# Audio tower, one core: another order of the small tile work on VectorE and GpSimd between the products of a recurrence

## The chip, the cores and the metric

The kernel runs on one core of a Trainium2 chip. A core has TensorE (matrix products, results into PSUM), VectorE, ScalarE, GpSimd (no access to PSUM) and SyncE, which here issues all DMAs. Each engine works through a queue of its own in program order and waits on semaphores where it needs another's result. The profile calls them PE (and PEld for weight loads), DVE, ACT, POOL and SP. The metric is the device time of one execution in microseconds; lower is better.

## What is computed

An audio signal of 64 rows is cut into 158 frames, transformed, passed through a self-referential fast-weight attention and then through a mixture of experts. The part that matters here is the attention, for each frame and head, over 64 steps:

```python
h = _layernorm(frames_transformed)
normed = _layernorm(h) * ln_gamma + ln_beta
q, k, v, rk, rv, beta, rbeta = split(normed @ W_slow.T)
q, k, rk = softmax(q), softmax(k), softmax(rk)
beta, rbeta = sigmoid(beta), sigmoid(rbeta)
_, z = scan(fw_step, W0, (q, k, v, beta))         # linear, solved per tile by matrix products
def rec_step(carry, inp):                         # not linear: one step after the other
    R, h = carry
    zt, kt, vt, bt = inp
    qh = softmax(h)
    v_old = einsum('bhij,bhj->bhi', R, kt)
    R = R + (bt * (vt - v_old))[..., :, None] * kt[..., None, :]
    h = zt + einsum('bhij,bhj->bhi', R, qh)
    return (R, h), h
```

The second scan is kept as a sum over earlier steps: the state of step t is z plus, over all rows s up to t, a value row U[s] times the score K[s] . softmax(h). So step t costs work that grows with t.

## The kernel before

**Tiles.** 160 frames (158 and two of padding) go in 80 tiles of two. For each tile, `tiles_and_recurrence` transforms the frames, normalises them twice (`norm1`, `norm2`), projects them, takes three softmaxes, forms the Gram matrices of the keys, solves the first scan with powers of a 64 x 64 matrix (rounds of products on TensorE, copied out of PSUM by ScalarE) and writes rk, U and z to DRAM. The body for tile i does the powers of tile i, the projections and softmaxes of tile i+1 (`rest`), and the frames and layer norms of tile i+2 (`ln`).

**The recurrence.** Sixteen tiles make a pair of groups (g = 0 and 1), whose 64 steps run beside the next 16 tiles. So the first 16 tiles run alone, then four chains of 64 steps run beside 16 tiles each, and a fifth beside the feed-forward stage. Below, a chain's tiles are counted from 0 to 15. One step for one group is: key products K[0..t] * expo (`prod<-K,expo`, L193), scores as their sums (L212, VectorE), value products (`prod<-U,scores`, L199; a sixth of the rows and the z row on ScalarE, L258 and L260), the state as a sum over the rows (`sums`, L226) and its maximum (L230, VectorE), and the exponential (L270 and L273, ScalarE), which the next step's key products need. From step 8 on both products are GpSimd's; in steps 0 to 7, which fill tile 0 of a chain, they are VectorE's. GpSimd does the two groups in turn: key products of both, then value products of both.

**What sets the order.** The order is written out by hand. In the body of each engine, `recur(x, k, a, b)` issues those parts of the recurrence that fall between the fractions a and b of tile k; between such calls stand the tile's own operations. Where a part falls depends on k, because later steps are dearer and fewer of them go beside a tile (nine in tile 1, two in tile 15).

**The operations touched.** On VectorE: `sums(rest, n)`, a row sum (L818) and its reciprocal (L821) for each of the three softmaxes, which wait for ScalarE's exponential (L954); `scale_values` (L811), which TensorE's Gram matrices wait for; `norm1_stats` (L762 to L767), the variance of the frames; `norm1` (L775 to L781), which needs the first root and gives the second variance; `norm2` (L787), which needs the second root; and `mask_causal_grams` (L841). On GpSimd: `normalise(rest, n)` (L1107), expd times the reciprocal, for the three softmaxes, and `rstd_of(ln, n)` (L1100), the two roots. TensorE turns the three normalised softmaxes (L555), ScalarE copies the turned keys out (`copy_turned`, L962) at fraction 0.62 of its own order, and the last round of products (L977 and L984 are its first copies) waits for them.

Of the kernel before, what the change touches and what calls it, by code (L numbers as in the profile page):

```python
# [71 lines left out]
def beside_tile(k, f, until):  # L72

    return [] if k is None else parts_in(position(k, f), position(k, until))
# [223 lines left out]
def tiles_and_recurrence(nc, recurrence, frames_d, mdct_d, wslow_d, gamma_d, beta_d, masks_d, res_d, rk_d, u_d, z_d):  # L298
# [6 lines left out]
    with ExitStack() as ctx:  # L305
# [454 lines left out]
        def _(dve):  # L760
# [8 lines left out]
            def norm1_stats(j):  # L769
                dve.wait_ge(mdct_full, j + 1)  # L770
                norm_stats(j, 0, ab[1][:, 0:IN])
# [18 lines left out]
            def rates(j):  # L790
                dve.wait_ge(bexp1_ok, j + 1)
                dve.reciprocal(rate[:], bexp1[:]).then_inc(rate_ok, 1)

            def shift(j, n):
                src = ab[(2, 0, 1)[n]][:, 0:HD].rearrange("p (h d) -> p h d", h=H)
                dve.wait_ge(proj_full, 6 * j + (2, 3, 4)[n])
                dve.tensor_reduce(rowmax[:, n, :], src, AX_X, ALU.max).then_inc(rowmax_ok, 1)
                dve.wait_ge(rowmax_ok, 3 * j + n + 1)
                if not (isinstance(j, int) and j == 0):
                    dve.wait_ge(soft_ok, 3 * (j - 1) + n + 1)  # L800
                dve.tensor_tensor(expd[:, n, :].rearrange("p (h d) -> p h d", h=H), src,
                                  rowmax[:, n, :].unsqueeze(2).to_broadcast([P, H, D]), ALU.subtract)\
                    .then_inc(shifted_ok, 1)

            def scale_values(j, n):
                dve.wait_ge(proj_full, 6 * j + 5 + n)
                if n == 0:
                    dve.wait_ge(rate_ok, j + 1)
                    if not (isinstance(j, int) and j == 0):
                        dve.wait_ge(x_full, 12 * j - 10)  # L810
                dve.tensor_tensor(values[:, n, :].rearrange("p (h d) -> p h d", h=H),  # L811
                                  ab[(2, 0)[n]][:, 0:HD].rearrange("p (h d) -> p h d", h=H),
                                  rate[:, n * H:(n + 1) * H].unsqueeze(2).to_broadcast([P, H, D]), ALU.mult)\
                    .then_inc(values_ok, 1)

            def sums(j, n):
                dve.wait_ge(exp_ok, 3 * j + n + 1)
                dve.tensor_reduce(rowsum[:, n, :], expd[:, n, :].rearrange("p (h d) -> p h d", h=H), AX_X, ALU.add)\  # L818
                    .then_inc(rowsum_ok, 1)
                dve.wait_ge(rowsum_ok, 3 * j + n + 1)  # L820
                dve.reciprocal(rowinv[:, n, :], rowsum[:, n, :]).then_inc(rowinv_ok, 1)  # L821
# [14 lines left out]
            def mask_causal_grams(j, odd):  # L836

                dve.wait_ge(gram_full, 6 * j + 4 + odd + 1)
                if not (isinstance(j, int) and j == 0):
                    dve.wait_ge(ring_full, OWN_USES * j)  # L840
                dve.tensor_tensor(AT[:].rearrange("p (n b) c -> p b n c", b=2)[:, odd, :, :],  # L841
                                  ab[(2, 0)[odd]][:, 0:H // 2 * S].rearrange("p (n c) -> p n c", c=S),
                                  mask_causal.unsqueeze(1).to_broadcast([P, H // 2, S]), ALU.mult)\
                    .then_inc(masked_ok, 1)

            def recur(x, k, f, until):

                recurrence.on_dve(dve, x, beside_tile(k, f, until))
# [21 lines left out]
            def body(i, rest, ln, x, k):  # L870

                recur(x, k, 0.00, 0.12)
                if rest is not None:
                    rates(rest)
                recur(x, k, 0.12, 0.14)
                if rest is not None:
                    shift(rest, 0)
                recur(x, k, 0.14, 0.18)
                if rest is not None:
                    shift(rest, 1)  # L880
                recur(x, k, 0.18, 0.32)
                if rest is not None:
                    shift(rest, 2)
                recur(x, k, 0.32, 0.36)
                if rest is not None:
                    scale_values(rest, 0)
                recur(x, k, 0.36, 0.40)
                if rest is not None:
                    sums(rest, 0)
                recur(x, k, 0.40, 0.42)  # L890
                if rest is not None:
                    sums(rest, 1)
                recur(x, k, 0.42, 0.46)
                if rest is not None:
                    sums(rest, 2)
                recur(x, k, 0.46, 0.52)
                if rest is not None:
                    scale_values(rest, 1)
                recur(x, k, 0.52, 0.54)
                if ln is not None:  # L900
                    norm1_stats(ln)
                recur(x, k, 0.54, 0.58)
                if ln is not None:
                    norm1(ln)
                recur(x, k, 0.58, 0.60)
                mask_causal_grams(i, 0)
                recur(x, k, 0.60, 0.62)
                if ln is not None:
                    norm2(ln)
                recur(x, k, 0.62, 0.68)  # L910
                mask_causal_grams(i, 1)
                recur(x, k, 0.68, 0.86)
                if rest is not None:
                    mask_strict_grams(rest, 0)
                recur(x, k, 0.86, 0.88)
                if rest is not None:
                    mask_strict_grams(rest, 1)
                recur(x, k, 0.88, 0.92)
                if rest is not None:
                    mask_strict_grams(rest, 2)  # L920
                recur(x, k, 0.92, 0.95)
                if rest is not None:
                    mask_strict_grams(rest, 3)
                recur(x, k, 0.95, 1.00)

            schedule(dve, prologue, body, lambda x: None)

        @block.scalar
# [167 lines left out]
        @block.gpsimd  # L1096
        def _(pool):
            def rstd_of(j, n):
                pool.wait_ge(vareps_ok, 2 * j + n + 1)
                pool.tensor_tensor(rstd[:, n:n + 1], vareps[:, n:n + 1], minus_half[:], ALU.pow).then_inc(rstd_ok, 1)  # L1100

            def normalise(j, n):
                if n == 0 and not (isinstance(j, int) and j == 0):
                    pool.wait_ge(turned_ok, 3 * j)
                    pool.wait_ge(rk_out, 32 * j)
                pool.wait_ge(rowinv_ok, 3 * j + n + 1)
                pool.tensor_tensor(soft[:, n, :].rearrange("p (h d) -> p h d", h=H),  # L1107
                                   expd[:, n, :].rearrange("p (h d) -> p h d", h=H),
                                   rowinv[:, n, :].unsqueeze(2).to_broadcast([P, H, D]), ALU.mult)\
                    .then_inc(soft_ok, 1)  # L1110

            def recur(x, k, f, until):

                recurrence.on_pool(pool, x, beside_tile(k, f, until))

            def prologue():
                pool.wait_ge(half_set, 1)
                rstd_of(0, 0)
                rstd_of(0, 1)
                for n in range(3):  # L1120
                    normalise(0, n)
                rstd_of(1, 0)
                rstd_of(1, 1)

            def body(i, rest, ln, x, k):
                recur(x, k, 0.00, 0.42)
                if rest is not None:
                    normalise(rest, 0)
                recur(x, k, 0.42, 0.46)
                if rest is not None:  # L1130
                    normalise(rest, 1)
                recur(x, k, 0.46, 0.50)
                if rest is not None:
                    normalise(rest, 2)
                recur(x, k, 0.50, 0.56)
                if ln is not None:
                    rstd_of(ln, 0)
                recur(x, k, 0.56, 0.60)
                if ln is not None:
                    rstd_of(ln, 1)  # L1140
                recur(x, k, 0.60, 1.00)

            schedule(pool, prologue, body, lambda x: None)


# [538 lines left out]
```

## Time and profile before

| | us |
|---|---|
| median of three runs | 8328.26 (8320.73 to 8330.7) |
| profiled execution, its own time | 8330.32 |
| span of that execution in the profile | 8328.5 |
| GpSimd busy | 5326.8 |
| VectorE busy | 4962.5 |
| TensorE busy (matmul) | 5874.8 |
| ScalarE busy | 4421.4 |

The span is what the profile's times refer to; the execution's own time has 1.8 us more around it. The rows from the trace, further below, are one line for a group of instructions or for a stretch; a time in brackets is how long the engine sat idle before the instruction, and behind the arrow is what it waited for. Idle time of an engine that isn't the bound costs nothing.

### The profile page before, as it was taken

How to read it: one execution, taken by the hardware profiler on the slowest of the kernel's cores; microseconds unless marked ns; L12 is line 12 of the kernel's file. 1: busy time of each engine (PE TensorE's matmuls, PEld its weight loads, DVE VectorE, ACT ScalarE, POOL GpSimd, SP SyncE). 2: the span in 40 equal slices, each digit the busy share in tenths (PEclk: the TensorE clock that was granted, in tenths of full speed). 3: DMA queues.
4: the chain of work that ended last, by engine and by line, in shares of the span. 5: the costliest groups of instructions: out<-in, count | busy, mean ns of one | idle time of the engine just before them, and what ended most of it. 6: DMA issues, size and time to landing. Idle time of an engine off the chain costs nothing. (4 is left out here: it accounts for less than half of the span.)

```text
span 8328.5 us, 247014 instructions
## 1 busy us (share of the span) xinstructions
PE 5874.8 (71%) x100720; PEld 5072.0 (61%) x100720; DVE 4962.5 (60%) x8175; ACT 4421.4 (53%) x11994; POOL 5326.8 (64%) x1564
## 2 busy tenths in 40 slices
PE   8998766656766666666666666665566666699999
PEld 7777655555655555555555555554455555588888
DVE  3233767766667666667666667665566777722222
ACT  4444655544555444555544555544776665544444
POOL 1000789987789987689987689987467877600000
PEclk9999888778888777888877788777777777799999
DMA  1112100002100002100001100001100000000000
GB/s 29 25 23 82 22 16 19 17 15 77 24 16 18 18 15 64 36 16 18 18 15 50 45 21 18 15 17 49 72 12 15 10 15 10 12 17 18 19 16 13
DMA packets 417695, 213.50 MB, mean 26 GB/s; under 512 B 346762, under 2 KB 406164, under 8 KB 412436
## 3 DMA queue, kind: packets, MB, share of 16 engines
q1 hardware_dynamic: 416660, 198.56, 9.8%
q8 instruction: 789, 12.93, 0.7%
q14 instruction: 246, 2.02, 0.1%
HBM read 104.18 MB, written 94.31 MB: 24 GB/s over the span
## 5 line engine op out<-in xcount | busy, mean ns | idle before, releaser
L193 POOL TENSOR_TENSOR prod<-K,expo 128x576 f32<-128x576 f32 (+43 forms) x560 | 2866.1, 5135 | 604.3 <-ACT expo L273 602.5
L199 POOL TENSOR_TENSOR prod<-U,scores 128x512 f32<-128x512 f32 (+40 forms) x560 | 2128.6, 3865 | 125.5 <-DVE scores L212 125.5
L212 DVE TENSOR_REDUCE scores<-prod 128x1 f32<-128x64 f32 (+46 forms) x640 | 1478.6, 2317 | 1022.3 <-POOL prod L193 1021.9
L226 DVE TENSOR_REDUCE sums<-prod 128x64 f32<-128x128 f32 (+46 forms) x640 | 1523.7, 2381 | 481.1 <-POOL prod L199 266.5
L1396 PE MATMUL ffn_up<-ffn_x2T,ffn_w 128*128 128x256 f32 x3200 | 893.6, 421 | 379.7 <-ACT ffn_hid L1450 379.6
L623 PE MATMUL xps<-X,PQ 64*64 64x64 f32 x20480 | 930.5, 238 | 295.2 <-ACT PQ L977 266.6
L623 PEld LDWEIGHTS xps<-X,PQ 64*64 64x64 f32 x20480 | 819.7, 152 | 399.6 <-issue 399.0
L650 PE MATMUL ring<-PQ 64*64 64x64 f32 x20480 | 924.0, 232 | 193.5 <-ACT kqT L962 182.3
L1450 ACT ACTIVATE ffn_hid<-ffn_up,ffn_b 128x256 f32<-128x256 f32 x1600 | 692.8, 473 | 658.4 <-PE ffn_up L1396 649.6
L258 ACT ACTIVATE prod<-U,scores 128x64 f32<-128x64 f32 x3170 | 853.0, 403 | 329.6 <-DVE scores L212 328.8
L1407 PEld LDWEIGHTS ffn_dn<-ffn_w,ffn_hid 128*128 128x128 f32 x6400 | 906.2, 220 | 104.5 <-ACT ffn_hid L1450 50.6
L1407 PE MATMUL ffn_dn<-ffn_w,ffn_hid 128*128 128x128 f32 x6400 | 910.8, 303 | 63.2 <-ACT ffn_hid L1450 46.6
L646 PE MATMUL ring<-PQ 64*64 64x64 f32 x15360 | 665.2, 225 | 404.9 <-ACT PQ L973 393.7
L650 PEld LDWEIGHTS ring<-PQ 64*64 64x64 f32 x20480 | 812.5, 148 | 202.5 <-issue 202.4
L1396 PEld LDWEIGHTS ffn_up<-ffn_x2T,ffn_w 128*128 128x128 f32 x3200 | 594.8, 207 | 542.8 <-ACT ffn_hid L1450 474.8
L1107 POOL TENSOR_TENSOR soft<-expd,rowinv 128x512 f32<-128x512 f32 x240 | 247.4, 1047 | 918.3 <-DVE rowinv L821 917.8
L646 PEld LDWEIGHTS ring<-PQ 64*64 64x64 f32 x15360 | 573.1, 139 | 423.3 <-issue 421.9
L270 ACT ACTIVATE shift<-minus_max,einv 128x1 f32<-128x1 f32 x630 | 184.9, 294 | 1048.9 <-DVE minus_max L230 1047.9
L973 ACT COPY PQ<-ring 128x512 f32<-128x512 f32 x960 | 548.1, 585 | 280.5 <-PE ring L650 280.3
L1471 POOL TENSOR_TENSOR ffn_rstd<-ffn_vareps,ffn_minus_half 128x2 f32<-128x2 f32 x40 | 27.7, 692 | 1023.9 <-DVE ffn_vareps L1501 1023.0
L984 ACT COPY X<-xps 128x512 f32<-128x512 f32 x960 | 559.5, 585 | 177.0 <-PE xps L623 171.6
L1525 DVE SCALAR_TENSOR_TENSOR ffn_acc<-ffn_dn,ffn_cw,ffn_acc 128x128 f32<-128x128 f32 x800 | 242.2, 343 | 688.1 <-PE ffn_dn L1407 687.6
(116 smaller groups left out, 8420.1 us busy)
## 6 DMA issues: line engine op xcount, KB each, us to landing
rk_scratch<-soft SPq DMA_DIRECT2D x160, 128.0 KB, 2.6
u_scratch<-X SPq DMA_DIRECT2D x160, 128.0 KB, 2.7
z_scratch<-zrow SPq DMA_DIRECT2D x160, 128.0 KB, 2.8
ffn_hs<-h_scratch SPq DMA_DIRECT2D x160, 128.0 KB, 2.8
K<-rk_scratch SPq DMA_DIRECT2D x10, 1792.0 KB, 19.4
U<-u_scratch SPq DMA_DIRECT2D x10, 1792.0 KB, 23.5
Z<-z_scratch SPq DMA_DIRECT2D x10, 1792.0 KB, 27.0
frames<-in_frames SPq DMA_DIRECT2D x80, 96.0 KB, 2.8
```

Source lines behind the costliest of these rows:

```text
L193: eng.tensor_tensor(self.prod[g][:, 0:n, :], self.K[g][:, 0:n, :], self.expo[g][:].unsqueeze(1).to_broadcast([P, n, D]), ALU.mult).then_in ...
L199: eng.tensor_tensor(self.value_rows(g, t, m, n), self.U[g][:, m:n, :], self.scores[g][:, m:n].unsqueeze(2).to_broadcast([P, n - m, D]), AL ...
L212: dve.tensor_reduce(self.scores[g][:, 0:n], self.prod[g][:, 0:n, :], AX_X, ALU.add).then_inc(self.score_ok[g], 1)
L226: dve.tensor_reduce(self.sums[g][:, t % 2, :], self.value_rows(g, t, 0, n + 1).rearrange("p s d -> p d s"), AX_X, ALU.add).then_inc(self.s ...
L258: act.activation(self.value_rows(g, t, row, row + 1).rearrange("p s d -> p (s d)"), self.U[g][:, row, :], ACT.Identity, scale=self.scores[ ...
L623: return pe.matmul(xps[u // 2][w, h, :], Q[u][w, n, :], rhs, start=False, stop=last, skip_group_check=True)
L646: pe.matmul(bank[w, n * S:(n + 1) * S], Q[u][w, n, :], PW[u][w, n, :], start=True, stop=True)
L650: sq = pe.matmul(bank[w, (4 + n) * S:(5 + n) * S], PW[u][w, n, :], Q[u][w, n, :], start=True, stop=True)
L984: act.copy(X[s][:], xps[s][:]).then_inc(x_ok, 1)
L1396: pe.matmul(up[slot][:, 0:T], w1[:, e, f * P:(f + 1) * P], x2T[par][:], start=True, stop=True)\
L1407: last = pe.matmul(dn[e % 2][:, k * IN:(k + 1) * IN], hid[e % 2][:, f, k * P:(k + 1) * P], w2[:, e, f, :], start=(f == 0), stop=(f == FC - 1))
L1450: act.activation(hid[e % 2][:, f, :], up[n % 3][:, 0:T], ACT.Gelu, bias=b1[:, n:n + 1])\
```

## The change

The instructions are the same; their order on VectorE and GpSimd is another. On VectorE the row sums stand earlier (0.34, 0.36 and 0.38 instead of 0.40, 0.42 and 0.46), `scale_values(rest, 1)` and the statistics earlier (0.46 and 0.50 instead of 0.52 and 0.54), `norm1` later (0.62 instead of 0.58) and behind the first mask, and `norm2` later (0.78 instead of 0.62). On GpSimd the three normalisations stand later (0.49, 0.53 and 0.58 instead of 0.42, 0.46 and 0.50), the first root at 0.56 as before but now ahead of the third normalisation, and the second root at 0.70 instead of 0.60.

```diff
 VectorE
-                recur(x, k, 0.32, 0.36)
+                recur(x, k, 0.32, 0.34)
+                if rest is not None:
+                    sums(rest, 0)
+                recur(x, k, 0.34, 0.36)
                 if rest is not None:
                     scale_values(rest, 0)
-                recur(x, k, 0.36, 0.40)
-                if rest is not None:
-                    sums(rest, 0)
-                recur(x, k, 0.40, 0.42)
+                recur(x, k, 0.36, 0.38)
                 if rest is not None:
                     sums(rest, 1)
+                recur(x, k, 0.38, 0.42)
+                if rest is not None:
+                    sums(rest, 2)
...
 GpSimd
-                recur(x, k, 0.00, 0.42)
+                recur(x, k, 0.00, 0.49)
                 if rest is not None:
                     normalise(rest, 0)
...
```

GpSimd in tile 13 of the last chain beside tiles, steps 57 to 59 (128x3712 is the key product of step 57, 128x3776 that of step 58). Before:

```order
L193 TENSOR_TENSOR prod<-K,expo 128x3712 x2
L199 TENSOR_TENSOR prod<-U,scores 128x49x64 x2
L1107 TENSOR_TENSOR soft<-expd,rowinv 128x512
L193 TENSOR_TENSOR prod<-K,expo 128x3776
L1107 TENSOR_TENSOR soft<-expd,rowinv 128x512
L193 TENSOR_TENSOR prod<-K,expo 128x3776
L1107 TENSOR_TENSOR soft<-expd,rowinv 128x512
L1100 TENSOR_TENSOR rstd<-vareps,minus_half 128x1 x2
L199 TENSOR_TENSOR prod<-U,scores 128x50x64 x2
```

and with the change:

```order
L193 TENSOR_TENSOR prod<-K,expo 128x3712 x2
L199 TENSOR_TENSOR prod<-U,scores 128x49x64 x2
L193 TENSOR_TENSOR prod<-K,expo 128x3776 x2
L1107 TENSOR_TENSOR soft<-expd,rowinv 128x512 x2
L1100 TENSOR_TENSOR rstd<-vareps,minus_half 128x1
L1107 TENSOR_TENSOR soft<-expd,rowinv 128x512
L199 TENSOR_TENSOR prod<-U,scores 128x50x64 x2
L1100 TENSOR_TENSOR rstd<-vareps,minus_half 128x1
L193 TENSOR_TENSOR prod<-K,expo 128x3840 x2
```

The first normalisation has gone behind both key products of step 58, and a normalisation and both value products now stand between the two roots.

VectorE at the same place. Before:

```order
L226 TENSOR_REDUCE sums<-prod 128x64
L230 TENSOR_REDUCE minus_max<-sums 128x1
L811 TENSOR_TENSOR values<-ab,rate 128x512
L818 TENSOR_REDUCE rowsum<-expd 128x8
L821 RECIPROCAL rowinv<-rowsum 128x8
L818 TENSOR_REDUCE rowsum<-expd 128x8
L821 RECIPROCAL rowinv<-rowsum 128x8
L818 TENSOR_REDUCE rowsum<-expd 128x8
L821 RECIPROCAL rowinv<-rowsum 128x8
L212 TENSOR_REDUCE scores<-prod 128x59
```

and with the change:

```order
L818 TENSOR_REDUCE rowsum<-expd 128x8
L821 RECIPROCAL rowinv<-rowsum 128x8
L226 TENSOR_REDUCE sums<-prod 128x64
L230 TENSOR_REDUCE minus_max<-sums 128x1
L811 TENSOR_TENSOR values<-ab,rate 128x512
L818 TENSOR_REDUCE rowsum<-expd 128x8
L821 RECIPROCAL rowinv<-rowsum 128x8
L818 TENSOR_REDUCE rowsum<-expd 128x8
L821 RECIPROCAL rowinv<-rowsum 128x8
L811 TENSOR_TENSOR values<-ab,rate 128x512
L212 TENSOR_REDUCE scores<-prod 128x59
```

The first row sum has gone ahead of the second group's state of step 57, and the second `values` ahead of the scores of step 58.

GpSimd in tile 6 (128x2432 is the key product of step 37, 128x2496 that of step 38). Before:

```order
L199 TENSOR_TENSOR prod<-U,scores 128x32x64
L1107 TENSOR_TENSOR soft<-expd,rowinv 128x512 x2
L193 TENSOR_TENSOR prod<-K,expo 128x2496
L1100 TENSOR_TENSOR rstd<-vareps,minus_half 128x1
L193 TENSOR_TENSOR prod<-K,expo 128x2496
L1100 TENSOR_TENSOR rstd<-vareps,minus_half 128x1
L199 TENSOR_TENSOR prod<-U,scores 128x33x64 x2
```

and with the change:

```order
L1100 TENSOR_TENSOR rstd<-vareps,minus_half 128x1
L193 TENSOR_TENSOR prod<-K,expo 128x2496
L1107 TENSOR_TENSOR soft<-expd,rowinv 128x512
L199 TENSOR_TENSOR prod<-U,scores 128x33x64
L1100 TENSOR_TENSOR rstd<-vareps,minus_half 128x1
L199 TENSOR_TENSOR prod<-U,scores 128x33x64
```

Here the third normalisation, which stood ahead of both key products of step 38, now stands behind both.

## Rows read from the trace of the kernel before

**Rows 1.** The page, part 1: busy time of each engine.
```profile
PE 5874.8 (71%) x100720; PEld 5072.0 (61%) x100720; DVE 4962.5 (60%) x8175; ACT 4421.4 (53%) x11994; POOL 5326.8 (64%) x1564
```
**Rows 2.** Busy time of one stretch: start:end, length, engines, granted clock, DMA.
```profile
769.00:5794.00 5025.00, 3305.47 (x72106) 2829.95 (x72103) 3422.98 (x4842) 2619.31 (x7958) 4229.89 (x1210) 0.81 0.11 28
```
**Rows 3.** GpSimd's waits, tiles 1 to 15, second chain: us, times, longest.
```profile
POOL prod L193 <- ACT expo L273: 76.4, 33, 22.7
POOL soft L1107 <- DVE rowinv L821: 38.1, 11, 6.0
POOL rstd L1100 <- DVE vareps L767: 25.8, 11, 4.2
```
**Rows 4.** The same for tiles 1 to 15 of the fourth chain.
```profile
POOL soft L1107 <- DVE rowinv L821: 35.1, 10, 6.0
POOL rstd L1100 <- DVE vareps L767: 20.9, 9, 4.1
```
**Rows 5.** GpSimd in order of time, tile 13, second chain: start, us, instruction.
```profile
3088.33 1.04 POOL L1107 TENSOR_TENSOR soft<-expd,rowinv 128x512 f32<-128x512 f32 x1 [6.03 <-DVE rowinv L821]
...
3106.57 1.06 POOL L1107 TENSOR_TENSOR soft<-expd,rowinv 128x512 f32<-128x512 f32 x1
...
3112.28 0.55 POOL L1100 TENSOR_TENSOR rstd<-vareps,minus_half 128x1 f32<-128x1 f32 x1 [4.15 <-DVE vareps L767]
```
**Rows 6.** VectorE in order of time, the same tile.
```profile
3082.36 4.08 DVE L226 TENSOR_REDUCE sums<-prod 128x64 f32<-128x3776 f32 x1
...
3087.34 0.68 DVE L818 TENSOR_REDUCE rowsum<-expd 128x8 f32<-128x512 f32 x1
...
3106.66 4.09 DVE L212 TENSOR_REDUCE scores<-prod 128x59 f32<-128x3776 f32 x1 [3.71 <-POOL prod L193]
```
**Rows 7.** GpSimd in order of time, tiles 3, 5, 6, 7, 15, second chain.
```profile
2312.12 1.04 POOL L1107 TENSOR_TENSOR soft<-expd,rowinv 128x512 f32<-128x512 f32 x1 [4.15 <-DVE rowinv L821]
...
2468.62 2.05 POOL L1107 TENSOR_TENSOR soft<-expd,rowinv 128x512 f32<-128x512 f32 x2 [3.14 <-DVE rowinv L821]
...
2562.48 8.48 POOL L199 TENSOR_TENSOR prod<-U,scores 128x2112 f32<-128x2112 f32 x2
...
2615.35 1.04 POOL L1107 TENSOR_TENSOR soft<-expd,rowinv 128x512 f32<-128x512 f32 x1 [4.96 <-DVE rowinv L821]
...
3256.40 3.05 POOL L1107 TENSOR_TENSOR soft<-expd,rowinv 128x512 f32<-128x512 f32 x3 [3.37 <-DVE rowinv L821]
```
**Rows 8.** ScalarE, tiles 3, 5, 7, 15: the exponential's accumulator read, its end.
```profile
2311.18 0.19 ACT L273 ACTIVATION_READ_ACCUMULATOR expo<-sums,shift,einv 128x1 f32 x1
...
2468.42 0.19 ACT L273 ACTIVATION_READ_ACCUMULATOR expo<-sums,shift,einv 128x1 f32 x1
...
2611.95 0.19 ACT L273 ACTIVATION_READ_ACCUMULATOR expo<-sums,shift,einv 128x1 f32 x1
...
3256.20 0.19 ACT L273 ACTIVATION_READ_ACCUMULATOR expo<-sums,shift,einv 128x1 f32 x1
```
**Rows 9.** ScalarE in order of time, tile 6, and the last key copy of tile 13.
```profile
2556.12 0.59 ACT L962 COPY rkT<-ring 128x512 f32<-128x512 f32 x1 [0.23 <-PE ring L555]
...
2558.67 0.59 ACT L984 COPY X<-xps 128x512 f32<-128x512 f32 x1 [0.26 <-PE xps L623]
2560.92 1.61 ACT L258 ACTIVATE prod<-U,scores 128x64 f32<-128x64 f32 x6 [1.67 <-DVE scores L212]
...
3108.90 0.59 ACT L962 COPY rkT<-ring 128x512 f32<-128x512 f32 x1 [2.90 <-PE ring L555]
```
**Rows 10.** VectorE in order of time, tile 6: the state of step 38.
```profile
2566.85 2.82 DVE L226 TENSOR_REDUCE sums<-prod 128x64 f32<-128x2560 f32 x1 [0.94 <-POOL prod L199]
```
**Rows 11.** By line: count, ns min/median/max of one, first and last start.
```profile
L775 DVE TENSOR_SCALAR x<-ab,meanvar,rstd x80: 385/410/413, 12.0 to 5623.7; 128x128 f32<-128x128 f32 x80
L1506 DVE TENSOR_SCALAR ffn_x<-ffn_acc,ffn_meanvar,ffn_rstd x80: 334/341/8855, 5828.0 to 8272.3; 128x128 f32<-128x128 f32 x80
```
**Rows 12.** ScalarE's longest wait, tiles 1 to 15 of the second chain.
```profile
ACT shift L270 <- DVE minus_max L230: 223.0, 99, 10.6
```

More of the change, by code:

```diff
@@ L883, in body @@
                     shift(rest, 2)
-                recur(x, k, 0.32, 0.36)
+                recur(x, k, 0.32, 0.34)
+                if rest is not None:
+                    sums(rest, 0)
+                recur(x, k, 0.34, 0.36)
                 if rest is not None:
                     scale_values(rest, 0)
-                recur(x, k, 0.36, 0.40)
-                if rest is not None:
-                    sums(rest, 0)
-                recur(x, k, 0.40, 0.42)
+                recur(x, k, 0.36, 0.38)
                 if rest is not None:
                     sums(rest, 1)
+                recur(x, k, 0.38, 0.42)
+                if rest is not None:
+                    sums(rest, 2)
                 recur(x, k, 0.42, 0.46)
                 if rest is not None:
-                    sums(rest, 2)
-                recur(x, k, 0.46, 0.52)
-                if rest is not None:
                     scale_values(rest, 1)
-                recur(x, k, 0.52, 0.54)
+                recur(x, k, 0.46, 0.50)
                 if ln is not None:
                     norm1_stats(ln)
-                recur(x, k, 0.54, 0.58)
+                recur(x, k, 0.50, 0.58)
+                mask_causal_grams(i, 0)
+                recur(x, k, 0.58, 0.62)
                 if ln is not None:
                     norm1(ln)
-                recur(x, k, 0.58, 0.60)
-                mask_causal_grams(i, 0)
-                recur(x, k, 0.60, 0.62)
+                recur(x, k, 0.62, 0.68)
+                mask_causal_grams(i, 1)
+                recur(x, k, 0.68, 0.78)
                 if ln is not None:
                     norm2(ln)
-                recur(x, k, 0.62, 0.68)
-                mask_causal_grams(i, 1)
-                recur(x, k, 0.68, 0.86)
+                recur(x, k, 0.78, 0.86)
                 if rest is not None:
@@ L1125, in body @@
             def body(i, rest, ln, x, k):
-                recur(x, k, 0.00, 0.42)
+                recur(x, k, 0.00, 0.49)
                 if rest is not None:
                     normalise(rest, 0)
-                recur(x, k, 0.42, 0.46)
+                recur(x, k, 0.49, 0.53)
                 if rest is not None:
                     normalise(rest, 1)
-                recur(x, k, 0.46, 0.50)
+                recur(x, k, 0.53, 0.56)
+                if ln is not None:
+                    rstd_of(ln, 0)
+                recur(x, k, 0.56, 0.58)
                 if rest is not None:
                     normalise(rest, 2)
[L1135 to L1138, printed above, removed]
+                recur(x, k, 0.58, 0.70)
                 if ln is not None:
                     rstd_of(ln, 1)
-                recur(x, k, 0.60, 1.00)
+                recur(x, k, 0.70, 1.00)
             schedule(pool, prologue, body, lambda x: None)
```

## The prediction

> **What bounds the kernel now.** I start with the shares of busy time: GpSimd 5326.8 us of 8328.5, VectorE 4962.5, TensorE 71% [rows 1]. No engine is busy throughout, so the stage has to be found first. The busy time by stretch does that: in 5025 us, from 769 to 5794, the 64 tiles run that have a recurrence chain beside them, 16 tiles to a chain. There GpSimd is busy 4229.9 us (84%), VectorE 3423.0, TensorE 3305.5, ScalarE 2619.3, TensorE's granted clock is 0.81 [rows 2]. The chain of waits on the page is no help, since most of what it names is feed-forward work, past the stage that is changed.
>
> Then I read whom GpSimd waits for. In tiles 1 to 15 of the second chain (counted from 0) it sits idle 76.4 us for ScalarE's exponentials, 38.1 us for VectorE's row sums and 25.8 us for VectorE's variances [rows 3]. The first is part of the recurrence's own loop (product, sum, exponential, next product). The other two are waits of small tile work, a 1 us normalisation or a 0.55 us root, that stand in GpSimd's queue ahead of its products. The other chains give the same figures: the fourth has 35.1 and 20.9 [rows 4], a little less because the last tiles have no successor to prepare; the two that are not shown have 38.2 with 25.8, and 38.2 with 23.3. All four together: 149.6 us for row sums and 95.8 us for variances, **245.4 us**, 2.9% of the run. That is the most these waits can give. Tile 0 of each chain also waits, but there GpSimd has no products at all (steps 0 to 7 run on VectorE), so its idle time costs nothing.
>
> **Why these waits exist.** Tile 13 shows both. The first normalisation idles 6.03 us, until 3088.33 [rows 5], because VectorE does the sum of step 57 of the second half of the chains (4.08 us from 3082.36) and then `values` ahead of the row sums, which begin at 3087.34 [rows 6]. The exponentials were ready long before. The second root idles 4.15 us, until 3112.28 [rows 5], right behind the first: between the two roots VectorE must do norm1, and it stands in its queue behind the scores at 3106.66, which take 4.09 us [rows 6]. So GpSimd waits for a VectorE queue that is itself held up by a long reduction. Both kinds have a definite cure: put the normalisation behind one or two more products, and put one or two products between the roots.
>
> **The change, part by part.** No instruction of any engine is added or taken out, no DMA changes, and TensorE's and ScalarE's programs stay the same. What moves are three sum pairs (0.68 + 0.20 us each), two `values` (0.68), two mask products (0.42), norm1 and its statistics (some 1.6 and 0.9 us) on VectorE, and three 1.04 us normalisations and two 0.55 us roots on GpSimd. Their own time is paid before and after alike. What can change is idle time alone, so I go through the 15 tiles and ask of each wait whether something else is late next.
>
> *Waits that go whole.* In tile 13 the new order has the products of step 58 at once, then two normalisations, a root, the third normalisation. All three row sums are then ahead of step 58's scores; the first root needs statistics that come 1 us after the first scores of that step, with a product of 8.2 us running; the second root stands behind the two value products, some 12 us. The two waits, 6.0 and 4.2 us, are gone, and the product that moves forward finds its exponential ready, as it did under the wait. The same holds, by the order of the rows, for tiles 12 and 14, for tiles 2, 4, 8 and 9, and for most of tile 11.
>
> *Waits that come back under another name.* Where a normalisation stood ahead of a key product, that product must now find its exponential. GpSimd was free at the start of the row less its idle time; ScalarE's accumulator read tells when the exponential was there [rows 7, 8]. Tile 3: free at 2307.97, exponential at 2311.37, so 3.4 us of 4.15 stay. Tile 5: free at 2465.48, there at 2468.61: 3.1 of 3.14 stay. Tile 7: free at 2610.39, there at 2612.14: 1.8 of 4.96 stay. Tile 15: free at 3253.03, now with two normalisations (2.0 us) as filling, there at 3256.39: 1.3 of 3.37 stay. Together 9.6 us per chain. In tiles 3, 5 and 15 the exponential is late since ScalarE takes the third exp of the tile first, which waits for VectorE's third shift; that is not changed. The row sum that now stands ahead of the state's sum falls into VectorE's wait for ScalarE there.
>
> *A new wait.* ScalarE copies the three transposed keys before it goes on with the recurrence. In tile 13 its last copy ends 1.9 us after the third normalisation (1.06 us from 3106.57 [rows 5]; 0.59 us from 3108.90 [rows 9]). In tile 6 the third normalisation moves from before the products of step 38 to behind both. ScalarE's rows for the first value rows of step 38 come behind these copies: the copy of `rkT` begins at 2556.12, the two copies after it end at 2559.26, 2.6 us after its end [rows 9], and then the rows and the z row take about 1.9 us (1.61 for the rows [rows 9]). So the sum of step 38 can begin 1.9 + 2.6 + 1.9 = 6.3 us after the third normalisation; it takes 2.82 us [rows 10], the maximum and the exponential about 1.2, and the key product of step 39 can begin after 10.3 us. GpSimd has 8.48 us of value products [rows 7] and a 0.55 us root to do in that time, less overlap, some 8.8. A new wait of 1.5 us. Tile 11 has the same form with longer products: about 1 us. In tiles 5, 7, 10 and 13 the same copies are also late, but the recurrence rows they hold up are needed later than they end.
>
> *Nothing either way.* The first 16 tiles have no products on GpSimd and run at TensorE's and ScalarE's pace; the moved normalisation waits for the first root there, but well before TensorE turns the keys. Tile 0 and tile 1 of a chain: under 1 us each way. The feed-forward stage has its own code, unchanged.
>
> **The sum.** Per chain 9.6 us stay, 1.5 + 1 are new, and I add 0.2 for rounding: 12.3. Four chains: 245.4 - 49.2 = **196 us** of idle time gone from GpSimd's queue. It is on the path in tiles 2 to 15, since GpSimd has no other idle time there than the exponentials', so it goes to the end one for one. The profiled execution took 8330.3 us, which makes 8134; the median of before is 2.1 us under it, so I put **8132 us**, 2.4% less. Bounds: if all 245 go and nothing comes back, 8083. If every key product moved forward found its exponential as late as in tile 3 (four fifths of the wait stays), the row sums would give 0.2 x 150 = 30 us and the roots 96, less 10 for the new waits: 116, 8212.
>
> **A rule against it.** norm1 begins with a `tensor_scalar`, which ran mostly while GpSimd waited for the root. It will now run beside products of 4 to 9 us nearly everywhere. The rows show 385 to 413 ns for all 80 of them, the one of tile 6 among them, which ran beside a product; the similar line of the feed-forward takes 341 ns in the median and 8855 at most [rows 11]. So one of the two kinds is blocked by GpSimd and the other isn't. The Trainium skill, page "SBUF — State Buffer", section "Who interferes with whom", says that a `tensor_scalar` can enter a mode that takes the port pair shared with GpSimd, and then the second to start blocks for the whole instruction. Taken at its word for norm1, it would wait half a product, about 4 us; norm1 stands ahead of a state's sum in five or six tiles, 4 x 6 x 4 = 96 us given back, 8228. The row of 80 decides against it: norm1 reads PSUM, the feed-forward line reads SBUF.
>
> **The rivals.**
> *Exponentials late nearly everywhere.* The waits move to the key products, by the mechanism of tiles 3 and 5, in tiles 7 to 15 also. For it: 76.4 us of this wait in a chain now [rows 3], and row sums now stand ahead of sums of the state. Against: in tile 13, with 10.2 us the largest part of a chain's 63.9, GpSimd would be free at 3082.30, and VectorE had by then done the first half's sum of step 57, since it began the second half's at 3082.36 [rows 5, 6]. 8165 to 8212; the blocked norm1 (8228) goes with it. Chance 0.13.
> *All of it goes.* 8083 to 8095, when ScalarE has more room in tiles 3 and 5 than I see. 0.05.
> *Slower: the third normalisation becomes the tile's own bound.* It now comes later by something between 2.6 us of small work (tile 13) and a pair of products (8.5 us in tile 6 for the value pair [rows 7]), and TensorE's turned keys, the last powers, and all of ScalarE's later copies follow from it. If that path had no slack, each tile would end some 5.5 us later: 60 x 5.5 - 196 = 134 us more than before, 8464. It decides from 3.3 us a tile on (196 / 60). Against it: ScalarE waits 223.0 us for the maxima of the recurrence in these 15 tiles [rows 12], 15 us a tile, so it has time to do its copies later. 0.05.
> *Nothing comes of it*, since VectorE rather than GpSimd sets the pace of a step: 8312 to 8345. VectorE is idle a third of the stage [rows 2], which speaks against it. 0.03.
>
> **Chances.** Forecast (8100 to 8165) 0.74. The range must leave out two in ten at most; it takes the forecast, the whole gain, and most of the first rival: 8085 to 8205. A difference of 0.2% (17 us) is about what a measurement can tell from none. Faster 0.92, the same 0.03, slower 0.05.
>
> **What would show it.** In the changed kernel's profile, in the same tiles of a chain: row sums' waits of GpSimd at most 3 us in tiles 1 to 15 of a chain, roots' under 3, and the wait for exponentials up from 76 to about 90 in a chain, with new entries of 3 us in tiles 3 and 5. GpSimd busy about the same 4230 us in a stretch that is about 4830 long. A chain, now 1256 us long (5025 / 4), should take about 1207. I am wrong if the wait for exponentials rises by more than 30 us in a chain (first rival), or if ScalarE's waits for TensorE grow by several us a tile (the slower one).

## The result, and the profile after

The changed kernel takes **8122.49 us** in the median of four runs (8114.81 to 8133.72), against 8329.48 (8320.73 to 8332.53) for the kernel before on the same chip: a ratio of 0.9754 [0.9737, 0.9771], 207 us less. The forecast was 8132 in a range of 8085 to 8205.

The profiled execution has a span of 8120.3 us. The page's part 1, busy time of each engine, of the changed kernel (before: [rows 1]):

```profile
PE 5886.5 (72%) x100720; PEld 5064.6 (62%) x100720; DVE 4961.0 (61%) x8175; ACT 4418.1 (54%) x11994; POOL 5320.5 (66%) x1564
```

Busy times and counts are those of before within 12 us, so what went is idle time. Busy time by stretch, the changed kernel: the stage of the four chains beside tiles, and what follows it (columns as in [rows 2]):

```profile
769.00:5586.00 4817.00, 3316.18 (x71957) 2819.29 (x71955) 3420.99 (x4839) 2613.80 (x7951) 4222.88 (x1209) 0.81 0.12 29
5586.00:8120.00 2534.00, 1879.05 (x11122) 1650.95 (x11117) 1303.71 (x2630) 1440.98 (x3325) 1025.11 (x264) 0.84 0.08 22
```

The stage has shrunk from 5025 us [rows 2] to 4817, that is 208. The rest is 2534 us long as it was before (8328 - 5794). All of the gain lies where it was looked for, and the granted clock of the stage is 0.81 in both.

GpSimd's waits in tiles 1 to 15 of the second chain of the changed kernel (us, times, longest), to be held against [rows 3]:

```profile
POOL prod L193 <- ACT expo L273: 86.6, 40, 19.6
```

The waits for row sums and for variances are gone, every one, and the wait for exponentials rose from 76.4 to 86.6. To weigh one against the other, the row of the variances has to be read again. Before, the window of [rows 3] began at 2098, inside a root that still belongs to tile 0, where an idle GpSimd costs nothing; without it the row is the second one here (GpSimd before; window from 2099):

```profile
2097.45 0.85 POOL L1100 TENSOR_TENSOR rstd<-vareps,minus_half 128x1 f32<-128x1 f32 x1 [2.55 <-DVE vareps L767]
POOL rstd L1100 <- DVE vareps L767: 23.3, 10, 4.2
```

The first chain has the same slip. So tiles 1 to 15 of the four chains had 149.6 us of waits for row sums and 90.7 for variances, 240.3 in all and not 245.4. On the whole page (part 5) the wait for exponentials went from 602.5 to 635.5 us, before and then with the change:

```profile
L193 POOL TENSOR_TENSOR prod<-K,expo 128x576 f32<-128x576 f32 (+43 forms) x560 | 2866.1, 5135 | 604.3 <-ACT expo L273 602.5
L193 POOL TENSOR_TENSOR prod<-K,expo 128x576 f32<-128x576 f32 (+43 forms) x560 | 2867.1, 5138 | 636.3 <-ACT expo L273 635.5
```

In the tiles of the four chains alone it went from 310.3 to 343.0 us. Even that hides a part: the wait ahead of a chain's first product, 22.7 us before and 19.6 now, is shorter because the last root of tile 0 comes later (it is 22.7 in the first experiment below, which leaves that root, and 19.6 in the second, which moves it). Between the first and the last product of a chain, summed over the four, the balance is this: 240.3 us of waits gone, 45.3 come back under the name of the exponentials (219.5 to 264.8), 4.7 us less busy time, 1.5 us of small gaps. That makes 201.2, and the four stretches shrank from 4673.2 to 4471.9 us. Of the other 7 us of the gain, 1.6 lie between the chains, and 5.2 ahead of the first: its first product starts at 859.8 us instead of 865.0. That start lies anywhere from 856.4 to 867.5 in the ten kernels profiled here, so these 5 us can't be put down to the change.

Tile 13 of the second chain, GpSimd in order of time (start, us, instruction), which answers to [rows 5]:

```profile
2995.01 16.40 POOL L193 TENSOR_TENSOR prod<-K,expo 128x3776 f32<-128x3776 f32 x2
3011.29 2.12 POOL L1107 TENSOR_TENSOR soft<-expd,rowinv 128x512 f32<-128x512 f32 x2
3013.29 0.62 POOL L1100 TENSOR_TENSOR rstd<-vareps,minus_half 128x1 f32<-128x1 f32 x1
3013.81 1.12 POOL L1107 TENSOR_TENSOR soft<-expd,rowinv 128x512 f32<-128x512 f32 x1
3014.81 11.97 POOL L199 TENSOR_TENSOR prod<-U,scores 128x3200 f32<-128x3200 f32 x2
3026.53 0.66 POOL L1100 TENSOR_TENSOR rstd<-vareps,minus_half 128x1 f32<-128x1 f32 x1
```

and VectorE in the same tile, which answers to [rows 6]:

```profile
2995.24 0.68 DVE L818 TENSOR_REDUCE rowsum<-expd 128x8 f32<-128x512 f32 x1
2996.07 4.07 DVE L226 TENSOR_REDUCE sums<-prod 128x64 f32<-128x3776 f32 x1
...
3003.30 4.09 DVE L212 TENSOR_REDUCE scores<-prod 128x59 f32<-128x3776 f32 x1
```

No bracket stands in GpSimd's rows: it works without a gap from 2995 to 3027. The first row sum is 16 us ahead of the first normalisation, where before it was 1.0 us ahead. GpSimd's time for this tile went from 86.0 to 75.9 us (mean of the four chains, from the end of the last product of a tile to that of the next), which is 10.1; the two waits of 6.03 and 4.15 us make 10.2.

### The profile page after: what moved, and what is told of

Read it like the earlier page. It is cut to its first block and busy times, and to the rows that moved or that the text cites. A ratio compares the mean times of both kernels' runs of the same rounds, so it can differ in the third digit from the quotient of the medians.

```text
span 8120.3 us, 247014 instructions
## 1 busy us (share of the span) xinstructions
PE 5886.5 (72%) x100720; PEld 5064.6 (62%) x100720; DVE 4961.0 (61%) x8175; ACT 4418.1 (54%) x11994; POOL 5320.5 (66%) x1564
## 3 DMA queue, kind: packets, MB, share of 16 engines
q1 hardware_dynamic: 416660, 198.56, 10.1%
## 5 line engine op out<-in xcount | busy, mean ns | idle before, releaser
L193 POOL TENSOR_TENSOR prod<-K,expo 128x576 f32<-128x576 f32 (+43 forms) x560 | 2867.1, 5138 | 636.3 <-ACT expo L273 635.5
```

Source lines behind the costliest of these rows:

```text
L193: eng.tensor_tensor(self.prod[g][:, 0:n, :], self.K[g][:, 0:n, :], self.expo[g][:].unsqueeze(1).to_broadcast([P, n, D]), ALU.mult).then_in ...
```

## The experiments

Each was timed beside the kernel before; savings are against its median in the same job, 8332.73 for the first four and 8334.27 for the others; it was 8329.48 beside the changed kernel, so a comparison of medians across these groups is good to some 5 us only. Ratios are to before, with the 95% interval.

**1 and 2: one kind of wait at a time.** The first puts row sums and normalisations as the change has them and leaves the statistics, `norm1`, `norm2` and the second root where they were, so that the roots have only the third normalisation between them. The second moves only the statistics, `norm1`, `norm2`, the masks and the second root.

```diff
 the change, with (e1_norms_only)
 VectorE: norm1_stats 0.54, norm1 0.58, mask 0 0.60, norm2 0.62
-                recur(x, k, 0.58, 0.70)
+                recur(x, k, 0.58, 0.60)
                 if ln is not None:
                     rstd_of(ln, 1)
 the change, with (e2_roots_only)
 VectorE: sums 0.40, 0.42, 0.46; scale_values 0.36, 0.52; norm1_stats 0.52
 GpSimd: normalise 0.42, 0.46, 0.50; rstd_of 0.56 and 0.70
```

> Of the change, the row sums forward on VectorE and the normalisations back on GpSimd; the roots at 0.56 and 0.60, and the statistics, norm1, norm2 and the masks as in the kernel before. Theory (the waits are an order of queues, and the two kinds are independent): GpSimd's waits for row sums in the four chains, 150 us before, are gone, and about a third of it comes back as waits for exponentials as in the changed kernel; of the 96 us for variances about 75 stay, since the third normalisation (1 us) now stands between the roots and fills a little. Some 120 us saved: 8210 us, ratio 0.984 to 0.988. Rival (only the two together free GpSimd, because another wait takes over at once): ratio over 0.993.

> Of the change, only the roots moved apart: second root at 0.70, norm1 behind the first mask, norm2 at 0.78, statistics at 0.52; row sums, values and normalisations as before. Theory: the waits for variances (96 us in the four chains) go and nothing else: ratio 0.988 to 0.989, some 8233 us; the waits for row sums stay at 150 us. What this run and the one with the norms alone save should add up to what the whole change saves, 207 us, within 20. Rival (the waits overlap or feed each other): the two savings add up to much more or much less.

Measured: 8186.49 us, 0.9828 [0.9812, 0.9844], and 8246.06 us, 0.9901 [0.9884, 0.9917]; savings of 146 and 87. GpSimd's waits in tiles 1 to 15 of the second chain, first of the one, then of the other:

```profile
POOL prod L193 <- ACT expo L273: 87.9, 41, 22.7
POOL rstd L1099 <- DVE vareps L767: 11.5, 10, 2.4
```

```profile
POOL prod L193 <- ACT expo L273: 73.7, 31, 19.6
POOL soft L1105 <- DVE rowinv L821: 38.1, 11, 6.0
POOL rstd L1098 <- DVE vareps L767: 3.1, 2, 2.4
```

Each cures its own kind, the second not quite: 12.3 us of variance waits are left in the four chains, and its ratio missed the 0.988 to 0.989 that were expected. The rise in the exponentials' wait comes with the normalisations (87.9), not with the roots (73.7), as the tile-by-tile working had it. The first saved more than was expected: the variance waits fell to 11.5 us of 23.3 instead of staying nearly whole, because a normalisation of 1 us between the two roots is itself a piece of cover: a wait was 2.3 us long on average (23.3 / 10) and is 1.15 now (11.5 / 10). In the four chains the first experiment takes away 46.0 of the 90.7 us that the second was meant to cure. That is why the two savings add up to 233 where the change gave 207. The difference of 26 is over the 20 that were allowed for, though each ratio is known to 13 us only.

**3 and 4: must both engines move?** A row sum can be made early on VectorE, or its reader put late on GpSimd. The third experiment has only VectorE's new order, with the normalisations at their old places; the fourth only GpSimd's, with the row sums and `values` at their old places.

```diff
 the change, with (e3_sums_forward)
-                recur(x, k, 0.00, 0.49)
+                recur(x, k, 0.00, 0.42)
                 if rest is not None:
                     normalise(rest, 0)
 (normalise 1 and 2 at 0.46 and 0.50, both roots as in the change)
 the change, with (e4_norms_back)
 VectorE: sums 0.40, 0.42, 0.46; scale_values 0.36, 0.52; norm1_stats 0.52
```

> The changed kernel with GpSimd's three normalisations back at 0.42, 0.46 and 0.50; VectorE as changed, roots as changed. Theory: a row sum that stands ahead of the long reduction is enough, GpSimd's normalisation need not move: waits for row sums under 15 us in the four chains, and the new wait of tile 6 (1.5 us a chain) is gone, because the third normalisation is early again: 8110 to 8130, ratio to before 0.974 to 0.976. Rival (the normalisation itself had to move back): the 150 us come back, ratio 0.985 or more.

> The changed kernel with VectorE's row sums and values at their old places (0.36 to 0.52; statistics at 0.52), GpSimd as changed. Theory: the normalisation that comes one or two products later finds its row sum even where that stands behind a long reduction: waits for row sums under 25 us in the four chains, ratio 0.974 to 0.979. Rival (the row sum has to move too): ratio 0.983 or more.

Measured: 8120.88 us, 0.9748 [0.9732, 0.9765], and 8142.21 us, 0.9773 [0.9757, 0.9789]. The same waits, of the third and then of the fourth:

```profile
POOL prod L193 <- ACT expo L273: 76.3, 33, 19.6
POOL soft L1106 <- DVE rowinv L821: 6.3, 5, 2.2
POOL rstd L1099 <- DVE vareps L767: 0.7, 1, 0.7
```

```profile
POOL prod L193 <- ACT expo L273: 83.3, 37, 19.6
POOL soft L1105 <- DVE rowinv L821: 3.4, 1, 3.4
POOL rstd L1098 <- DVE vareps L767: 2.4, 1, 2.4
```

Either move alone, beside the roots', brings almost everything; together they bring no more than the sums' alone. With the sums forward alone a chain keeps 6.3 us of row-sum waits (24.0 in the four, where under 15 were expected), but the exponentials' wait stays at 76.3, where the whole change has none and 86.6. In tiles 5, 7 and 15 the wait mostly changes its name: 2.2, 1.3 and 1.4 us for row sums in the third experiment, 3.2, 2.0 and 1.5 us more for exponentials with the whole change. In tile 6 it is new. GpSimd in tile 6, from the third normalisation past the second value product of step 38, in the changed kernel and in the third experiment:

```profile
2497.59 1.04 POOL L1107 TENSOR_TENSOR soft<-expd,rowinv 128x512 f32<-128x512 f32 x1
...
2503.26 4.30 POOL L199 TENSOR_TENSOR prod<-U,scores 128x2112 f32<-128x2112 f32 x1
...
2509.14 5.61 POOL L193 TENSOR_TENSOR prod<-K,expo 128x2560 f32<-128x2560 f32 x1 [1.57 <-ACT expo L273]
```

```profile
2508.16 11.19 POOL L193 TENSOR_TENSOR prod<-K,expo 128x2560 f32<-128x2560 f32 x2
```

(128x2560 is the key product of step 39, the one that was forecast to wait.) The new wait is there with the change, 1.57 us against 1.5 forecast, and is gone when the third normalisation stands ahead again. ScalarE in tile 6 of the changed kernel shows why it came:

```profile
2499.91 0.58 ACT L962 COPY rkT<-ring 128x512 f32<-128x512 f32 x1 [7.49 <-PE ring L555]
...
2502.67 0.58 ACT L984 COPY X<-xps 128x512 f32<-128x512 f32 x1 [0.48 <-PE xps L623]
2503.15 1.61 ACT L258 ACTIVATE prod<-U,scores 128x64 f32<-128x64 f32 x6
```

The key copy waits 7.49 us (0.23 before, [rows 9]) for the turn that follows the late normalisation, and the recurrence's rows stand behind it in ScalarE's queue. The copy ends 1.9 us after the normalisation, the last of the copies 2.8 us later, and the rows begin at once.

**5 to 7: the wait that is left.** What stays is GpSimd's wait for exponentials, and in tiles 3 and 5 it was put down to ScalarE taking the third exp of a tile first. In the changed kernel ScalarE waits, in tiles 1 to 15 of the second chain (us, times, longest):

```profile
ACT shift L270 <- DVE minus_max L230: 174.9, 97, 4.6
ACT expd L954 <- DVE expd L801: 114.5, 29, 9.1
```

The second row is tile work, an exponential that waits for VectorE's shift, with rows of the recurrence behind it. The fifth experiment puts the third exp behind the copy of X in the second round of powers, the sixth the first exp behind the copies of the first round, the seventh does both.

```diff
 ScalarE, the change with (e7_both_exps_later; 5 and 6 have one of the two)
-            def round_(i, level, x, k, f, until):
+            def round_(i, level, x, k, f, until, rows=(None, None)):
...
+                if rows[0] == 2 and rows[1] is not None:
+                    exp_rows(rows[1], 2)
...
+                if rows[0] == 0 and rows[1] is not None:
+                    exp_rows(rows[1], 0)
...
-                if rest is not None:
-                    exp_rows(rest, 0)
...
-                round_(i, 0, x, k, 0.140, 0.280)
+                round_(i, 0, x, k, 0.140, 0.280, (0, rest))
...
-                if rest is not None:
-                    exp_rows(rest, 2)
...
-                round_(i, 1, x, k, 0.320, 0.460)
+                round_(i, 1, x, k, 0.320, 0.460, (2, rest))
```

> The changed kernel; on ScalarE alone the third exponential of the softmaxes (expd) is taken after the first copy of X in round 1 instead of ahead of that round, so that ScalarE does the value rows of the step that runs there before it waits for VectorE's third shift. Theory (what stayed of the waits in tiles 3, 5, 7 and 15, 3.5 + 3.2 + 1.9 + 1.6 us a chain, is the third shift and exponential ahead of ScalarE's value rows): GpSimd's wait for exponentials falls in those tiles to 1.3, 1.5, 0.3 and 0.5 us, and a little in tile 2; about 8 us a chain, 8085 to 8100 us, ratio 0.970 to 0.973. Rival (that rest is the length of the loop sum, maximum, exponential itself): no change from the changed kernel, 0.975.

> The changed kernel; on ScalarE alone the first exponential of the softmaxes is taken after the third copy of powers in round 0 instead of ahead of that round. Theory (the 2 to 4 us waits for exponentials once in each of tiles 3 to 10, the same before and after the change, are ScalarE waiting for VectorE's first shift with its value rows queued behind): about 17 us a chain go, 8040 to 8070, ratio 0.965 to 0.969. Rival (they are the loop's own length): no change, 0.975.

> Both of these together on top of the changed kernel. Theory: the savings add up, about 100 us under the changed kernel: 8010 to 8040, ratio 0.961 to 0.965. Rival: the one only uncovers the other, ratio as the better of the two.

Measured: 8098.59 us, 0.9717 [0.9701, 0.9733]; 8052.92 us, 0.9664 [0.9648, 0.968]; and 8025.17 us, **0.963 [0.9614, 0.9646]**, the fastest version here. Under the changed kernel's median these are 24, 70 and 97 us (31, 75 and 103 by the ratios), so the two add up. GpSimd's wait for exponentials in the second chain, of the fifth, the sixth and the seventh:

```profile
POOL prod L193 <- ACT expo L273: 78.6, 39, 19.6
```

```profile
POOL prod L193 <- ACT expo L273: 65.9, 37, 19.6
```

```profile
POOL prod L193 <- ACT expo L273: 59.2, 34, 19.6
```

In the seventh, ScalarE's own wait for the shift, in the same tiles:

```profile
ACT expd L954 <- DVE expd L801: 20.6, 8, 4.5
```

From 114.5 to 20.6 us. Most of those microseconds cost nothing before; but 27.4 us of them a chain (86.6 - 59.2) had been handed on to GpSimd. The third exp explains less of tiles 3 and 5 than the prediction said. With it moved, the exponentials' wait in these tiles fell from 8.1 to 6.4 and from 5.2 to 4.2 us, half or less of the 3.6 and 2.9 that the change had added there; in tiles 7 and 15 it fell from 2.0 to 0.3 and from 2.3 to 0.8. Tile 8 shows the larger half, the first exp. GpSimd in the kernel before, with the change, and in the sixth experiment:

```profile
2688.02 6.29 POOL L193 TENSOR_TENSOR prod<-K,expo 128x2880 f32<-128x2880 f32 x1 [4.24 <-ACT expo L273]
```

```profile
2620.72 12.57 POOL L193 TENSOR_TENSOR prod<-K,expo 128x2880 f32<-128x2880 f32 x2 [4.24 <-ACT expo L273]
```

```profile
2591.94 12.54 POOL L193 TENSOR_TENSOR prod<-K,expo 128x2880 f32<-128x2880 f32 x2 [1.25 <-ACT expo L273]
```

The change left this wait alone to the hundredth, and moving the exp took 3 us of it.

**8: when does a late normalisation cost?** The slower rival was a third normalisation so late that the tile hangs on it. The experiment moves all three later still, the first root ahead of them.

```diff
 GpSimd, the change with (e8_norms_late)
-                recur(x, k, 0.00, 0.49)
+                recur(x, k, 0.00, 0.56)
+                if ln is not None:
+                    rstd_of(ln, 0)
                 if rest is not None:
                     normalise(rest, 0)
 (normalise 1 at 0.59, normalise 2 at 0.62, the second root at 0.70)
```

> The changed kernel with GpSimd's normalisations still later: 0.56 (behind the first root), 0.59 and 0.62. Theory (the tile's own path has slack; only where ScalarE's key copies stand ahead of the recurrence's work is a later third normalisation paid): new waits for exponentials of some 2 us in tiles 2, 4 and 5, 1 more in tile 6, and the end of tile 15 about 3 us later; 20 to 45 us more than the changed kernel, 8140 to 8170, ratio 0.977 to 0.981. Rival (the slower one of the prediction: the turned keys set the end of a tile): 2 us or more in each of the 60 tiles, over 8240, ratio over 0.989.

Measured: 8179.56 us, 0.9817 [0.9801, 0.9833], 57 us over the changed kernel's median. GpSimd's wait for exponentials in the second chain:

```profile
POOL prod L193 <- ACT expo L273: 96.3, 41, 19.6
```

9.7 us more, and not in every tile: in the second chain tile 2 takes 83.8 us instead of 79.6, tile 5 68.8 instead of 66.7, tile 4 79.7 instead of 77.9, tile 6 1.4 more and tile 15 2.0, while tiles 7 to 14 are as long as with the change to 0.3 us. Tile 2, GpSimd and then ScalarE:

```profile
2207.46 1.05 POOL L1107 TENSOR_TENSOR soft<-expd,rowinv 128x512 f32<-128x512 f32 x1
...
2211.21 6.31 POOL L193 TENSOR_TENSOR prod<-K,expo 128x1408 f32<-128x1408 f32 x2 [2.19 <-ACT expo L273]
```

```profile
2209.79 0.58 ACT L962 COPY rkT<-ring 128x512 f32<-128x512 f32 x1 [5.71 <-PE ring L555]
2210.27 0.30 ACT L270 ACTIVATE shift<-minus_max,einv 128x1 f32<-128x1 f32 x1
```

The recurrence's exponential starts in ScalarE's queue the moment the key copy is done. It is the mechanism of tile 6 again, now in tile 2, and by the times above in the other tiles with short products too. The new waits in the tiles add up to what was expected, 10 us a chain (384.3 us in the four chains against 343.0), with 4 us instead of 2 in tile 2 and less in tiles 4 and 15. The loss was larger than expected because of what lies outside the tiles. The two profiled executions differ by 48 us (8168.6 - 8120.3) and not by 57. Of these, 44.8 lie between the first and the last products of the chains, and 7.6 between one chain's last product and the next one's first (88.0, 88.0 and 85.6 us where the change has 85.3, 86.0 and 82.5); 3.4 us are won back ahead of the first chain, where the start scatters anyway. The expectation had no term for the stretch between the chains.

## Why the prediction was right, and by how much it was off

*Where the time is.* Right. The gain lies in the stage of the four chains, it is idle time of GpSimd, and it goes to the end one for one: 195 us of waits less, 201 us less between the products, 4.7 of them busy time. The stage is 4817 us long (forecast about 4830), a chain 1204 (1207), GpSimd's busy time 4223 (4230).

*Waits that go whole.* Right, in all tiles named; tile 13 gave its 10.2 us. The total was read 5.1 us too high, 245.4 for 240.3, since two of the four windows took in the last root of tile 0, of which the same text says that its waits cost nothing.

*Waits that come back.* Right in place and size. In the second chain the exponentials' wait rose by 3.6 us in tile 3 (forecast 3.4), 2.9 in tile 5 (3.1), 2.0 in tile 7 (1.8) and 1.6 in tile 15 (1.3). The reason given for tiles 3 and 5, the third exp ahead in ScalarE's queue, holds for a part of the wait only, as the fifth experiment shows; what makes up the rest there was not tested.

*The new wait.* Right in tile 6: 1.57 us for 1.5, and by the working's own steps, 1.9 + 2.8 + 1.8 us where 1.9 + 2.6 + 1.9 stood. Wrong in tile 11, where about 1 us was put down by likeness and not worked out: the wait there stayed at 2.8 us.

*The sum.* 196 us forecast, 207 measured (8329.48 - 8122.49). The forecast's own terms can be held against the trace: 240.3 us gone instead of 245.4, and 45.3 / 4 = 11.3 us a chain come back instead of 12.3, so 195.0 us of waits where 196.2 stood. Of the 12.3, the 1 us for tile 11 and the 0.2 for rounding did not come. What is over, 13 us between the two profiled executions, had no term in the sum: 4.7 us of busy time and 1.5 of small gaps in the chains, 1.6 between them, and the 5.2 ahead of the first chain, which scatter from kernel to kernel. So the 11 us by which the forecast was off are not the size of a wait that was misjudged. Tile 1 with the stretch ahead of it took 162.6 us for 162.8, as good as nothing, as forecast.

*The rule against it.* The `tensor_scalar` of `norm1` and the line that idled for the first root, in the changed kernel by line (count, ns min/median/max, first and last start; then the idle time ahead of it):

```profile
L775 DVE TENSOR_SCALAR x<-ab,meanvar,rstd x80: 391/402/412, 11.8 to 5423.4; 128x128 f32<-128x128 f32 x80
  POOL rstd L1100: 4.6, 18
L1506 DVE TENSOR_SCALAR ffn_x<-ffn_acc,ffn_meanvar,ffn_rstd x80: 333/341/8853, 5619.4 to 8064.1; 128x128 f32<-128x128 f32 x80
```

Before, `norm1` stood still 107.9 us in 56 places for the root, with GpSimd mostly idle beside it. Now it waits 4.6 us; 58 of the 80 begin while a product of GpSimd runs (23 before), and these take 391 to 404 ns. So the blocking that would have given 8228 isn't there for this line, which reads PSUM. The line of the feed-forward, which reads SBUF, still takes 8853 ns at most, and 23 of its 80 take over 1 us. The longest, GpSimd's row and then VectorE's:

```profile
7011.78 17.62 POOL L193 TENSOR_TENSOR prod<-K,expo 128x4096 f32<-128x4096 f32 x2 [1.15 <-ACT expo L273]
7019.83 9.65 DVE L1506 TENSOR_SCALAR ffn_x<-ffn_acc,ffn_meanvar,ffn_rstd 128x128 f32<-128x128 f32 x2
```

It ends at 7029.48, with the product's end at 7029.40. The two lines differ in more than this source, so that PSUM is the reason stays an inference.

*The rivals.* "Exponentials late nearly everywhere" needed a rise of over 30 us a chain; it was 10.2. "All of it goes" fell by the same 10.2. The slower one named its sign, ScalarE waiting longer for TensorE by several us a tile. ScalarE's rows for these waits, in tiles 1 to 15 of the second chain, before and then with the change:

```profile
ACT PQ L973 <- PE ring L650: 20.6, 17, 4.0
ACT kqT L962 <- PE ring L555: 9.8, 3, 9.1
ACT rkT L962 <- PE ring L555: 8.3, 5, 4.6
```

```profile
ACT PQ L973 <- PE ring L650: 23.0, 24, 4.7
ACT rkT L962 <- PE ring L555: 15.0, 7, 7.5
ACT kqT L962 <- PE ring L555: 14.7, 5, 6.4
```

Together they rose by 14 us, nearly all of it in the copies of the keys, and all of ScalarE's waits for TensorE by 18 (143 to 161), 1.2 us a tile, so the sign did not come. The wait for the recurrence's maxima fell by 48, from 223.0 [rows 12] to 174.9. That fits the slack that was argued from that row. The eighth experiment shows the edge of it: later by another step, the cost appears, but mostly in tiles of the first half of a chain, and 57 us in all against the 330 of the rival.

*What the prediction missed* is no term of its sum, but the better change: it read the 76.4 us of exponentials as the recurrence's own loop. Nearly a third of what is there with the change, 27.4 us a chain, was small tile work in ScalarE's queue, the same fault that it had found in VectorE's.

## What to carry to other kernels

In an engine's in-order queue a 1 us operation that waits for another engine costs the whole lateness of that engine's queue: find the long reduction ahead of its source, and either put the source ahead of that reduction or the reader behind one more piece of its own long work; here either of the two was nearly enough. Ask then what stands behind every small operation that is moved back (here ScalarE's key copies), because its lateness comes back there, where the pieces of long work are shorter than the delay. When a wait seems to belong to the loop that bounds the kernel, look at the queue of the engine that is waited for before calling it inherent: an independent wait ahead of the producer, harmless for an engine that is half idle, is handed on to the one that is not.

## What was not expected of the hardware

GpSimd's products did not slow down when they no longer paused: the 560 key products take 5126 ns in the median before and 5148 after, with VectorE's long reductions beside them all the time, and VectorE's sum of step 57 takes 4.07 us where it took 4.08 [rows 6]. The one line that was found to stretch beside GpSimd's products, L1506 above, stands in the feed-forward stage, which has the same length in both kernels.
